# Three weight matrices of a DeepFM kernel laid out in DRAM in runs of 464 and 400 bytes

## Chip, cores and metric

The kernel runs on all 8 cores of one Trainium2 chip, each core on its own eighth of the batch. The metric is the device time of the slowest core in microseconds. Three runs of the kernel before took 980.92, 983.1 and 998.66 us; their median is 983.1 us.

## The reference, cut to what matters

A click model for 16384 examples with 39 fields of 26000 values each. Every field's row of 64 floats is looked up and gated; the rows go through a transform per field (for a factorization term) and, side by side, through three dense layers of 400.

```python
idx = x + OFFSETS[None, :]                       # x: [16384, 39]
sv = sigmoid(sparse_var * 15.0); sv = where(sv > 0.001, sv, 0.0)
embed_x = emb_table[idx] * sv                    # [16384, 39, 64]
trans = einsum('bfi,foi->bfo', embed_x, Wt) + bt
sum_f = trans.sum(axis=1)
fm = 0.5 * sum(sum_f * sum_f - (trans * trans).sum(axis=1), axis=-1, keepdims=True)
lin = lin_table[idx].sum(axis=1) + lin_bias
h = embed_x.reshape(B, -1)                       # [16384, 2496]
for W, b, g, be in ((W1, b1, g1, be1), (W2, b2, g2, be2), (W3, b3, g3, be3)):
    h = relu((h @ W + b) * (BN_INV * g) + be)    # W1: 2496x400, W2 and W3: 400x400
return sigmoid(squeeze(lin + fm + h @ Wout + bout, axis=1))
```

## The kernel before, in words

Each core has 2048 examples, in 16 tiles of 128. The tiles are worked in five groups of 4, 4, 4, 3 and 1 tiles (`GROUP_TILES`). The 39 fields are taken in 20 pairs (the last pair has one field), so there are 5 x 20 = 100 steps; step n is pair k = n % 20 of group g = n // 20.

*The gathers (POOL).* For every step, tile and field of the pair POOL issues one indirect DMA (L224) that fetches 128 rows of 260 bytes (64 floats of the embedding and the linear weight) from `table` into `rows`: 8 gathers in a step of four tiles, 624 in all. At most two gathers are in flight (`IN_FLIGHT = 2`): gather i first waits on the semaphore of its slot (`rows_in`), until gather i - 2 has landed. `rows` has a ring of four steps (`RING = 4`), so that POOL also waits until step n - 4 was transposed (PE) and its linear weights taken (DVE, L374).

*The step's work.* PE transposes the rows of a step (L240), DVE copies and gates them into `xT` (L365), PE multiplies `xT` by the pair's transform (L253, into `q_ps`) and by the pair's rows of W1 (L263, into four banks `h_ps`; in the last group L257); ACT squares `q_ps` (L465) and DVE adds the squares (L413). After a group's 20 steps ACT takes the first layer from `h_ps`; the second and third layers of that group (L284, with W2 and W3) are done in nine jobs, one after every second step of the next group. Those of the last group stand at the very end (L324).

*The weights (SP).* SP's queue first loads the indices (L188), then W1 in ten parts of two pairs each (L195), then W2 and W3 (L200). In each of the 128 partitions W1 takes 20 x 464 floats (`W1W = 464`: the 400 columns of W1 and, between them, the 64 columns of the pair's transform), W2 and W3 take 4 x 400 floats. Parts 0 and 1 of W1 are issued at once. Part i from 2 on is issued when the gathers of step 2(i - 2) have landed (L193), which is four steps ahead of the step that first needs it; W2 and W3 when those of steps 17 and 18 have landed (L199). DVE's `build_wt` (L355) waits for part i of W1 (`w1_in`) ahead of step 2i and copies the transform out of it. The first user of W2 is the first job, after step 21; of W3 the fifth job, after step 29 (`w23_in`).

*The path of the weights in DRAM.* The host lays W1 out as [128, 20, 464] and W2 and W3 as [128, 4, 400], so that what one partition takes in one load is one run: 2 x 464 x 4 = 3712 bytes of W1, 4 x 400 x 4 = 6400 bytes of W2 or W3.

Of the kernel before, what the change touches and what calls it, by code (L numbers as in the profile page):

```python
# [13 lines left out]
P = 128  # L14
# [19 lines left out]
RING = 4  # L34
IN_FLIGHT = 2
W1_PART = 2


CHUNKS = 4
# [28 lines left out]
def step_of(n):  # L68
    return n // PAIRS, n % PAIRS


def gathers_to(n):

    return sum(GROUP_TILES[s // PAIRS] * len(PAIR_FIELDS[s % PAIRS]) for s in range(n + 1))


def landed(slot, gathers):

    return 16 * len(range(slot, gathers, IN_FLIGHT))
# [21 lines left out]
def deepfm(nc, table, rx, field_offsets, consts, w1, w2, w3, out):  # L101
    ctx = ExitStack()
    with ctx:
        def sb(name, shape, dt=F32):
            return ctx.enter_context(nc.sbuf_tensor(name, shape, dt))
# [4 lines left out]
        def sem(name):  # L110
            return ctx.enter_context(nc.semaphore(name))
# [5 lines left out]
        w1_sb = sb("w1_sb", [P, PAIRS, W1W])  # L117
# [37 lines left out]
        const_in = sem("const_in")  # L155
        w1_in = [sem(f"w1_in{i}") for i in range(PAIRS // W1_PART)]
        w23_in = [sem(f"w23_in{i}") for i in range(2)]
# [28 lines left out]
        @block.sync  # L186
        def _(sp):
            sp.dma_start(index[:, :, :].rearrange("p t f -> p (t f)"), rx).then_inc(rx_in, 16)  # L188
            for i in range(PAIRS // W1_PART):
                if i >= 2:  # L190
                    n = W1_PART * (i - 2)
                    for slot in range(IN_FLIGHT):
                        sp.wait_ge(rows_in[slot], landed(slot, gathers_to(n)))  # L193
                ks = slice(W1_PART * i, W1_PART * (i + 1))
                sp.dma_start(w1_sb[:, ks, :], w1[:, ks, :]).then_inc(w1_in[i], 16)  # L195
            for i, (to, w) in enumerate(((w2_sb, w2), (w3_sb, w3))):
                n = PAIRS - 3 + i
                for slot in range(IN_FLIGHT):
                    sp.wait_ge(rows_in[slot], landed(slot, gathers_to(n)))  # L199
                sp.dma_start(to[:, :, :], w).then_inc(w23_in[i], 16)  # L200
            for g in range(GROUPS):
                at, to = P * FIRST_TILE[g], P * FIRST_TILE[g + 1]
                sp.wait_ge(y_taken, JOBS * (g + 1))
                sp.dma_start(out[:, at:to], probs[:, at:to]).then_inc(stored, 16)
            sp.wait_ge(stored, 16 * GROUPS)
# [143 lines left out]
        def _(dve):  # L349
            def build_wt(i):  # L350
                dve.wait_ge(w1_in[i], 16)
                for k in range(W1_PART * i, W1_PART * (i + 1)):
                    for half in range(len(PAIR_FIELDS[k])):
                        at = slice(E * half, E * (half + 1))
                        last = nc.vector.tensor_copy(wt_sb[at, k, at], w1_sb[at, k, S_COL:S_COL + E])  # L355
                    last.then_inc(wt_ready, 1)
# [81 lines left out]
            for n in range(STEPS):  # L438
                g, k = step_of(n)
                if g == 0 and k % W1_PART == 0:  # L440
                    build_wt(k // W1_PART)
# [165 lines left out]
```

## Time and profile before

| | |
|---|---|
| median of three runs | 983.1 us (980.92 to 998.66) |
| the profiled execution | 978.09 us |
| its span (core 7, the slowest) | 976.1 us |
| spans of all cores | 960.2 to 976.1 us |
| PE, POOL, DVE, ACT busy | 67%, 61%, 15%, 11% of the span |
| DMA | 27.98 MB in 22163 packets; 29 GB/s over the span |
| rows, by the gathers | 20.81 MB, 19968 packets |
| indices and weights, by SP's queue | 6.72 MB, 1882 packets |

The span runs from the first to the last instruction of the core; the execution's time has some 2 us around it. A queue q0 is that of the gathers, q1 is SP's, q10 is ACT's. The share of a queue is the time that its packets took, out of the time of 16 DMA engines over the stretch in question: 10% of a stretch of 1 us is 0.1 x 16 x 1 = 1.6 us of engine time. In lists of waits, "issue" means that the engine waited for nothing that the profile shows.

### The profile page before, as it was taken

The page shows a single profiled execution, that of the slowest core. Times are in us where ns is not written, and L with a number is a line of the kernel's source. Part 1 is how long each engine was busy: PE and PEld are TensorE (multiplying, and loading weights), DVE is VectorE, ACT ScalarE, POOL GpSimd, SP SyncE. Part 2 cuts the span into 40 slices and gives each one's busy share as a digit, 9 for nine tenths or more (in the row PEclk, how much of TensorE's full clock was granted, in tenths as well). Part 3 has the DMA queues.
Part 4 walks back from the last instruction along what each step waited for, and adds up shares of the span by engine and source line. Part 5 has one row for each costly group of instructions (what it writes and reads, how often), then busy time and mean ns, then how long its engine had stood idle before and what let it go on. Part 6 is the DMA issues. An engine that isn't in the chain of part 4 may idle for free.

```text
span 976.1 us, 4980 instructions; the slowest of 8 cores (960.2 to 976.1 us)
## 1 busy us (share of the span) xinstructions
PE 649.2 (67%) x1574; PEld 289.4 (30%) x1574; DVE 144.8 (15%) x359; ACT 107.4 (11%) x172; POOL 596.5 (61%) x628
## 2 busy tenths in 40 slices
PE   0555555555676666643978773297677755699898
PEld 0222222222232222211323331143224322344436
DVE  2111111111211111000221100121121100113220
ACT  0000000000210000000121000010021100113222
POOL 5666666565666666665666666566666666566540
PEclk9977777777788878866888787598897986899995
DMA  3111111113111111111111111011111111011100
GB/s 93 43 43 43 43 41 41 39 24 86 24 25 23 24 22 24 25 22 22 20 22 24 23 23 25 19 22 23 21 25 23 22 23 25 18 24 21 20 16 1
DMA packets 22163, 27.98 MB, mean 29 GB/s; under 512 B 10357, under 2 KB 10487, under 8 KB 22138
## 3 DMA queue, kind: packets, MB, share of 16 engines
q0 software_dynamic: 19968, 20.81, 11.4%
q1 hardware_dynamic: 1882, 6.72, 2.2%
q8 instruction: 13, 0.21, 0.1%
q10 hardware_dynamic: 288, 0.15, 0.1%
q14 instruction: 12, 0.10, 0.0%
HBM read 27.62 MB, written 0.01 MB: 28 GB/s over the span
## 4 chain that ended last, share of the span: by engine, by line
DMA 45%; issue 19%; another core or an unknown queue 14%; POOL 11%; PE 9%; DVE 1%; ACT 1%; POOLq 0%; DVEq 0%
DMA rows<-table,index 45%; POOL rows L224 11%; PE y_ps L284 2%; PE h_ps L263 2%; PE h_ps L324 2%; PE q_ps L253 1%; PE h_ps L257 1%; PE x_ps L240 1%; ACT sq L465 0%; DMA index<-rx 0%; PE y_ps L298 0%; POOLq L223 0%; DVE acc L413 0%; PE y_ps L294 0%
## 5 line engine op out<-in xcount | busy, mean ns | idle before, releaser
L224 POOL DMA_INDIRECT rows<-table,index x624 | 596.2, 956 | 348.3 <-DMA rows<-table,index 203.5
L263 PE MATMUL h_ps<-xT,w_sb 128*128 128x512 f32 (+6 forms) x640 | 326.7, 660 | 5.0 <-ACT hA L475 4.9
L240 PE MATMUL x_ps<-const_sb,rows 128*128 128x128 f32 (+1 forms) x320 | 71.9, 352 | 317.8 <-DMA rows<-table,index 260.7
L263 PEld LDWEIGHTS h_ps<-xT,w_sb 128*128 128x128 f32 (+3 forms) x640 | 142.5, 224 | 200.9 <-issue 179.9
L365 DVE TENSOR_SCALAR xT<-x_ps,gate_sb 128x512 f32<-128x512 f32 (+2 forms) x100 | 64.3, 643 | 694.4 <-PE x_ps L240 427.4
L240 PEld LDWEIGHTS x_ps<-const_sb,rows 128*128 128x128 f32 (+1 forms) x320 | 45.6, 175 | 389.5 <-issue 336.9
L253 PE MATMUL q_ps<-xT,wt_sb 128*128 128x512 f32 (+2 forms) x200 | 122.4, 703 | 0.4 <-DVE xT L365 0.4
L465 ACT ACTIVATE sq<-q_ps,const_sb 128x512 f32<-128x512 f32 (+4 forms) x95 | 57.0, 600 | 535.9 <-PE q_ps L253 355.8
L413 DVE TENSOR_TENSOR acc<-acc,sq 128x512 f32<-128x512 f32 (+4 forms) x95 | 55.7, 586 | 107.6 <-ACT sq L465 91.9
L284 PE MATMUL y_ps<-hB,w_sb 128*128 128x512 f32 (+7 forms) x128 | 58.6, 590 | 0.0
L284 PE MATMUL y_ps<-hA,w_sb 128*128 128x512 f32 (+7 forms) x128 | 56.9, 575 | 0.0
L253 PEld LDWEIGHTS q_ps<-xT,wt_sb 128*128 128x128 f32 x200 | 39.7, 246 | 3.9 <-issue 2.9
L284 PEld LDWEIGHTS y_ps<-hB,w_sb 128*128 128x128 f32 (+3 forms) x128 | 22.4, 184 | 33.8 <-issue 32.3
L284 PEld LDWEIGHTS y_ps<-hA,w_sb 128*128 128x128 f32 (+3 forms) x128 | 19.6, 165 | 34.8 <-issue 32.8
L475 ACT ACTIVATE hB<-y_ps,shift_sb,scale_sb 128x512 f32<-128x512 f32 (+3 forms) x16 | 12.0, 749 | 126.3 <-remote 58.8
L257 PE MATMUL h_ps<-w_sb,xT 128*128 128x464 f32 (+1 forms) x40 | 19.3, 563 | 0.9 <-DMA rows<-table,index 0.9
L475 ACT ACTIVATE hA<-y_ps,shift_sb,scale_sb 128x512 f32<-128x512 f32 (+1 forms) x12 | 9.0, 750 | 91.7 <-remote 47.1
L475 ACT ACTIVATE hA<-h_ps,shift_sb,scale_sb 128x512 f32<-128x512 f32 (+4 forms) x22 | 14.5, 669 | 17.1 <-remote 5.8
L374 DVE TENSOR_TENSOR lin_parts<-rows 128x4 f32<-128x4 f32 (+2 forms) x95 | 14.8, 155 | 0.0
L298 PE MATMUL y_ps<-hA,const_sb 128*1 128x512 f32 (+2 forms) x30 | 11.8, 537 | 0.0
L324 PE MATMUL h_ps<-hB,w_sb 128*128 128x128 f32 (+3 forms) x32 | 9.1, 455 | 0.0
L324 PE MATMUL h_ps<-hA,w_sb 128*128 128x128 f32 (+3 forms) x32 | 8.9, 448 | 0.1
(41 smaller groups left out, 70.9 us busy)
## 6 DMA issues: line engine op xcount, KB each, us to landing
rows<-table,index POOLq DMA_INDIRECT x624
w_sb<-w SPq DMA_DIRECT2D x10, 464.0 KB, 3.5
w_sb<-w SPq DMA_DIRECT2D x2, 800.0 KB, 4.4
index<-rx SPq DMA_DIRECT2D x1, 312.0 KB, 3.7
const_sb<-consts ACTq DMA_DIRECT2D x1, 125.5 KB, 5.9
out<-probs SPq DMA_DIRECT2D x3, 2.0 KB
offsets<-field_offsets ACTq DMA_DIRECT2D x1, 19.5 KB, 3.4
out<-probs SPq DMA_DIRECT2D x1, 1.5 KB
```

The source lines that it names most:

```text
L224: pool.indirect_dma_start(rows[:, n % RING, j, EW * half:EW * (half + 1)], None, table, bass.IndirectOffsetOnAxis(ap=index[:, FIRST_TILE[g ...
L240: last = nc.tensor.transpose(x_ps[0:e, P * j:P * (j + 1)], rows[:, n % RING, j, 1:1 + e], identity)
L253: nc.tensor.matmul(q_ps[n % 2][0:e, 0:cols], wt_sb[0:e, k, 0:e], x, start=True, stop=True).then_inc(q_done, 1)
L257: nc.tensor.matmul(h_ps[0][:, 0:W1W], x, w1_sb[0:e, k, :], start=(k == 0), stop=(k == PAIRS - 1)).then_inc(multiplied, 1)
L263: last = nc.tensor.matmul(h_ps[m][0:width, 0:cols], w1_sb[0:e, k, P * m:P * m + width], x, start=(k == 0), stop=(k == PAIRS - 1))
L284: last = nc.tensor.matmul(y_ps[0:width, 0:cols], w[at, kk, cut], h[at, kk, 0:cols], start=(kk == 0), stop=(kk == CHUNKS - 1))
L324: last = nc.tensor.matmul(h_ps[m][0:width, 0:cols], w[at, kk, cut], h[at, kk, 0:cols], start=(kk == 0), stop=(kk == CHUNKS - 1))
L365: nc.vector.tensor_scalar(xT[0:e, n % 2, 0:cols], x_ps[0:e, 0:cols], gate_sb[0:e, k:k + 1], None, ALU.mult).then_inc(x_copied, 1)
L374: nc.vector.tensor_tensor(lin_parts[:, 0:tiles, k:k + 1], rows[:, n % RING, 0:tiles, 0:1], rows[:, n % RING, 0:tiles, PW - 1:PW], ALU.add) ...
L413: nc.vector.tensor_tensor(acc[0:e, g % 2, 0:cols], acc[0:e, g % 2, 0:cols], sq[0:e, n % 2, 0:cols], ALU.add).then_inc(acc_added, 1)
L465: nc.scalar.activation(to, q_ps[n % 2][0:e, 0:cols], ACT.Square, bias=bt_col[0:e, k:k + 1]).then_inc(squared, 1)
L475: return nc.scalar.activation(to, ps[at, 0:cols], ACT.Relu, bias=shift_sb[at, col:col + 1], scale=scale_sb[at, col:col + 1])
```

## The change

The three matrices lie in DRAM in another order. W1 is cut into runs of 116 floats (464 bytes), four for each pair and partition, W2 and W3 into runs of 100 floats (400 bytes), four for each of their four chunks and partition; the partition is now the index next to the last, so that two runs that follow one another in a partition lie 128 runs apart in DRAM. The loads have the same number, order, waits, sizes and places in SBUF; their source patterns walk the runs. What follows them in SBUF is the same as before, and so are all other instructions.

```diff
+W1_RUN = 116
+W23_RUN = 100
...
                 ks = slice(W1_PART * i, W1_PART * (i + 1))
-                sp.dma_start(w1_sb[:, ks, :], w1[:, ks, :]).then_inc(w1_in[i], 16)
+                sp.dma_start(w1_sb[:, ks, :].rearrange("p k (c w) -> p k c w", w=W1_RUN), w1[ks, :, :, :].rearrange("k c p w -> p k c w")).then_inc(w1_in[i], 16)
...
-                sp.dma_start(to[:, :, :], w).then_inc(w23_in[i], 16)
+                sp.dma_start(to[:, :, :].rearrange("p m (c w) -> p m c w", w=W23_RUN), w.rearrange("m c p w -> p m c w")).then_inc(w23_in[i], 16)
...
+    def in_runs(w, run):
+
+        return w.reshape(P, w.shape[1], -1, run).transpose(1, 2, 0, 3)
+
...
-        "w1": w1,
-        "w2": by_chunk(asnp(L0_rec_W2), 0),
-        "w3": by_chunk(asnp(L0_rec_W3), 1),
+        "w1": in_runs(w1, W1_RUN),
+        "w2": in_runs(by_chunk(asnp(L0_rec_W2), 0), W23_RUN),
+        "w3": in_runs(by_chunk(asnp(L0_rec_W3), 1), W23_RUN),
```

## Rows read from the trace of the kernel before

**Rows 1.** The page, the chain that ended last: its shares by engine.

```profile
DMA 45%; issue 19%; another core or an unknown queue 14%; POOL 11%; PE 9%; DVE 1%; ACT 1%; POOLq 0%; DVEq 0%
```

**Rows 2.** Stages, tile rows alone: window, us, then PE, PEld, DVE, POOL busy (count).

```profile
0.00:241.00 241.00, 19.32 (x76) 12.66 (x76) 2.96 (x19) 148.75 (x155) 0.82 0.21 50
241.00:455.00 214.00, 15.21 (x68) 9.92 (x68) 2.65 (x16) 141.86 (x150) 0.80 0.12 24
```

**Rows 3.** Waits of POOL, 0 to 241 us: us in total, times, longest.

```profile
POOL rows L224 <- DMA rows<-table,index: 75.7, 120, 2.9
POOL rows L224 <- issue: 11.3, 34, 2.3
```

**Rows 4.** Waits of POOL, 241 to 455 us.

```profile
POOL rows L224 <- DMA rows<-table,index: 42.3, 80, 1.8
POOL rows L224 <- issue: 30.1, 70, 1.8
```

**Rows 5.** Waits of POOL over the whole span: the ring of rows.

```profile
POOL rows L224 <- DVE lin_parts L374: 20.2, 5, 6.6
```

**Rows 6.** Timeline of POOL around seven loads of W1: the gather that waited longest.

```profile
22.68 0.94 POOL L224 DMA_INDIRECT rows<-table,index  x1 [1.90 <-DMA rows<-table,index]
44.84 0.94 POOL L224 DMA_INDIRECT rows<-table,index  x1 [1.36 <-DMA rows<-table,index]
66.31 0.94 POOL L224 DMA_INDIRECT rows<-table,index  x1 [0.99 <-DMA rows<-table,index]
92.99 0.94 POOL L224 DMA_INDIRECT rows<-table,index  x1 [2.57 <-DMA rows<-table,index]
138.67 1.46 POOL L224 DMA_INDIRECT rows<-table,index  x1 [2.04 <-DMA rows<-table,index]
163.07 0.94 POOL L224 DMA_INDIRECT rows<-table,index  x1 [1.99 <-DMA rows<-table,index]
189.34 1.33 POOL L224 DMA_INDIRECT rows<-table,index  x1 [2.18 <-DMA rows<-table,index]
```

**Rows 7.** The same around the loads of W2 and W3.

```profile
226.43 0.94 POOL L224 DMA_INDIRECT rows<-table,index  x1 [2.93 <-DMA rows<-table,index]
...
239.84 0.94 POOL L224 DMA_INDIRECT rows<-table,index  x1 [2.73 <-DMA rows<-table,index]
```

**Rows 8.** DMA queues, 134 to 140 us, with one load of W1: packets, MB, share.

```profile
q1 hardware_dynamic: 144, 0.48, 25.8%
```

**Rows 9.** DMA queues inside a load of W1, 42.9 to 43.6 us.

```profile
q1 hardware_dynamic: 74, 0.24, 87.2%
```

**Rows 10.** DMA queues inside the load of W2, 224 to 226 us.

```profile
q1 hardware_dynamic: 103, 0.57, 68.6%
```

**Rows 11.** DMA queues, 2.5 to 3 us: indices (q1), and offsets of 156 bytes a packet (q10).

```profile
q1 hardware_dynamic: 64, 0.16, 80.3%
q10 hardware_dynamic: 63, 0.01, 10.3%
```

**Rows 12.** DMA queues of core 4, 1.75 to 1.95 us: the offsets again.

```profile
q10 hardware_dynamic: 62, 0.01, 26.0%
```

**Rows 13.** The page, DMA issues: SP's weights, KB each, us from issue to landing.

```profile
w_sb<-w SPq DMA_DIRECT2D x10, 464.0 KB, 3.5
w_sb<-w SPq DMA_DIRECT2D x2, 800.0 KB, 4.4
```

**Rows 14.** Timeline: what first waits for W1's parts 0 and 7 (DVE) and W2 (PE).

```profile
19.46 0.75 DVE L365 TENSOR_SCALAR xT<-x_ps,gate_sb 128x512 f32<-128x512 f32 x1 [10.05 <-PE x_ps L240]
...
176.51 0.92 DVE L355 COPY wt_sb<-w_sb 64x64 f32<-64x64 f32 x4
...
284.00 3.79 PE L284 MATMUL y_ps<-hA,w_sb 128*128 128x512 f32 x8
```

**Rows 15.** Timeline of SP: the issue of W1's parts 6 and 7, merged, and of W2 and W3.

```profile
111.89 23.43 SPq L195 DMA_DIRECT2D w_sb<-w  x2
...
221.84 13.94 SPq L200 DMA_DIRECT2D w_sb<-w  x2
```

## The prediction

> **What bounds the kernel now.** I read the chain of waits first. The gathers' transfers are 45% of it and POOL's issue of them 11%, PE only 9% [rows 1]: the end is set by how soon one gather can follow another. The stages, cut to the tile that the gathers write, give the pace: 155 gathers in the first 241.0 us and 150 in the next 214.0 us [rows 2]. That is 1.55 us a gather in group 0, the start of the program counted in, and 1.43 us after it. The first stage holds all twelve weight loads, the second holds none.
>
> POOL's list of waits shows where the difference lies. In the first stage POOL was idle 75.7 + 11.3 = 87.0 us, over 154 gaps 0.565 us each [rows 3]; in the second 42.3 + 30.1 = 72.4 us over 150, 0.483 us each [rows 4]. So the loads as they are now cost the gathers about 0.082 x 154 = 12.7 us. The timeline shows how: at each load one gather waits far longer for the gather two before it than the mean 0.48 us of the second stage. At seven of the eight paced loads of W1 the longest wait is 0.99 to 2.57 us, with a mean of 1.86 (at the eighth it does not stand out) [rows 6]; at W2 and W3 it is 2.93 and 2.73 us, mean 2.83 [rows 7]. The weights are not late for anybody: a load of W1 lands 3.5 us after its issue, W2 or W3 after 4.4 us [rows 13], and their readers come much later (below). What a change of the loads does to the time is therefore what it does to gathers that run beside them.
>
> **What the change does to a load.** It removes and adds no instruction on any engine. It cuts the pieces. A load of W1 has 144 packets now [rows 8]; 128 of them are the partitions' runs of 3712 bytes (0.48 MB / 128) and 16 are small, one for each of the 16 DMA engines, so that an engine has 8 runs. After the change each partition takes 2 x 4 runs of 464 bytes: 1024 packets, 64 for an engine. W2 and W3 go from 8 runs of 6400 bytes an engine to 4 x 4 x 8 = 128 of 400 bytes. SP's queue should show about 10 x 1024 + 2 x 2048 = 14336 data packets in place of 1536, with the same bytes.
>
> *Price of a packet.* Inside a load of W1, 74 packets took 87.2% of 16 engines for 0.7 us: 9.77 us, 132 ns each [rows 9]. In the load of W2, 103 packets took 68.6% of 16 x 2 us: 213 ns each [rows 10]. The nearest small packets are the offsets, 156 bytes: 63 took 10.3% of 16 x 0.5 us, 13 ns each [rows 11]. Between 156 and 3712 bytes this makes (132 - 13) / 3556 = 0.0335 ns a byte, so 23 ns for 464 bytes and 21 ns for 400. There may be gaps that the packets' times leave out, but in the same half microsecond the two queues filled 80.3 + 10.3 = 90.6% of the engines with 127 packets, which leaves 0.75 us or 6 ns a packet [rows 11]. So 23 to 29 ns, and 21 to 27 ns; I take the lower ends, since that row's idle time also holds the start of the loads.
>
> *Price of a load.* An engine's work for a load of W1 goes from 8 x 132 = 1.06 us to 64 x 23.3 = 1.49 us, 0.43 us more. For W2 or W3 it goes from 8 x 213 = 1.70 us to 128 x 21.2 = 2.71 us, 1.01 us more. Together 10 x 0.43 + 2 x 1.01 = 6.3 us of each engine (with the 6 ns: 10 x 0.80 + 2 x 1.76 = 11.5 us).
>
> *From the load to the gathers.* That has a price in the trace of before, because the loads have two sizes: 1.70 - 1.06 = 0.64 us more engine time goes with 2.83 - 1.86 = 0.97 us more wait [rows 6, 7]. That is 1.5 us of gather delay for 1 us of load. I take 1.5 x 6.3 = 9.5 us (with the 6 ns 17 us). The floor of this factor is below nothing, as short packets may let gathers pass (second rival).
>
> *From the gathers to the end.* All loads lie in group 0, and POOL's gathers follow one another to the end, so a delay in group 0 is carried through. What could swallow it is POOL's wait for the ring of rows, 20.2 us in five places [rows 5]: there PE's side was behind and a later gather costs nothing. PE starts later by the same delay, since it waits for those gathers, so I count none of it; if all of it counted, the cost would be 0.
>
> **What is hidden and stays so.** Part 7 of W1 is issued at 111.89 + 23.43 = 135.3 us [rows 15] and DVE first needs it at 176.51 us [rows 14]: 41 us, of which the load uses 3.5. W2 is issued at 221.8 us and first used at 284.0 us [rows 14, 15]: 62 us. Part 0 must be there before DVE's copy at 19.46 us [rows 14], and SP issues it in the first microseconds. None of these covers is used up unless a load grows some tenfold. Behind a late part on DVE would stand the copy into `xT`, then PE and the ring, but that needs loads of 40 us. SP's own issue may take longer; nothing but later loads is queued behind it until the first result of 490 us on.
>
> **The sum.** The profiled execution took 978.09 us for a span of 976.1 us. 978.1 + 9.5 = 987.6 us, rounded to 988. The median of the three runs, 983.1 us, lies 0.5% above the profiled execution, so the forecast is one of a cost near 1% from either. With the bounds of the packet and of the ring the likeliest case itself reaches from 978 (all of it swallowed) to 995 us. A measurement of this kernel tells about 2% from no change, that is 19.6 us.
>
> **The page that speaks against it.** The rows put 13 ns on a packet of 156 bytes and show no surcharge for a small one [rows 11]. The Trainium skill, "DMA: Bandwidth & Descriptors", section Specifications, says that 512 bytes is the least for the full rate and that below it the engine reads, modifies and writes. All new runs are below that. If that doubled a packet (an estimate: 46 and 42 ns), the load's work would be 2.98 and 5.43 us, 26.7 us more in all, and by the same factor 40 us: 1018 us. The trace so far does not bear it out, but its small packets came once, at the start, with no gather beside them.
>
> **Rivals.**
> *Slower: the runs come one by one and hold the gathers.* Place: SP's queue during each load. Nothing in the trace shows SP's queue feeding more than the engines could take. The fastest feed of any queue is 62 packets in 0.2 us on core 4, 3.2 ns a packet for the whole core [rows 12], that is 51 ns for each of 16 engines. If feeding goes at that rate, a load of W1 lasts 1024 x 3.2 = 3.3 us and W2 6.6 us; that is 10 x 2.2 + 2 x 4.9 = 32 us more, 1010 us if the gathers wait just as long and 1026 us by the factor 1.5. It decides from a packet price p with 1.5 x (896 p - 14.0 us) = 19.6 us, p = 30 ns. For it: gathers do wait as long as a load lasts [rows 6, 7]. Against: that feed was a queue of tiny packets and perhaps not at its limit, and engines that wait for packets have time for gathers. Chance 0.22, with a surcharge on small packets counted in here.
>
> *Faster, but within 2%: gathers slip between short runs.* Today a gather meets runs of 132 to 213 ns; if it had to wait for one of 23 ns only, most of the present cost would go: up to 12.7 us [rows 3, 4], 965 us. For it: the offsets and the indices ran through the engines side by side, 63 and 64 packets in half a microsecond [rows 11]. Against: waits of 2 us beside a load with 1.06 us of work for an engine look like waiting for the whole load, not for one run. Chance 0.13. The Trainium skill, same page, section "Queues, rings and completion order", says that an engine changes queues at packet borders; by that rule this rival would hold if each run is a packet of its own.
>
> *The change does not do what it says.* The queue might join runs again, or the gathers not notice: 978 to 983 us. Against: in DRAM a partition's runs lie 128 runs apart. Chance 0.05.
>
> **How the numbers follow.** The forecast has 0.60: 988 us. The interleaving rival ends at 965, the slower one between about 1000 and 1026. I put the range at 966 to 1018 us: it holds the forecast's own 978 to 995, the third rival, most of the interleaving one and some two thirds of the slower one. Faster by over 2% needs more than the loads cost today, so only scatter is left: 0.03. Slower by over 2% is the first rival: 0.22. Within 2%: 0.75.
>
> **What would show it.** Right: about 14300 data packets of SP's queue with a time near 23 ns; loads of W1 longer by under 1 us, W2 and W3 by 1 to 2 us; longest waits of POOL near 2.5 us at W1 and 4.3 us at W2 and W3; idle time of POOL in group 0 up by about 10 us, and the later stages as long as before. Wrong: landing times of 6 us and more with waits that grow with them (slower rival); longest waits under 1 us at the loads (interleaving); DVE waiting for `w1_in` (cover gone).

## The result and the profile after

The changed kernel takes 985.55 us in the median of 22 runs (979.07 to 1005.91), the kernel before 981.44 us in the median of 22 runs beside them (974.35 to 1002.68). The ratio is 1.0059, with a 95% interval of 1.0035 to 1.0083: slower by 5.8 us, with 3.4 to 8.1 us inside the interval. In some executions the cores of one die, sometimes of both, run at a lower granted clock and take some per cent longer; medians hold these runs, ratios leave them out. The spans of the profiled execution are 959.7 to 982.7 us; core 1 is the slowest here, core 7 was it before.

The page of the changed kernel: SP's queue (packets, MB, share of 16 engines), the chain by engine, and SP's issues of weights (KB each, us to landing):

```profile
q1 hardware_dynamic: 14682, 6.72, 2.8%
...
DMA 32%; another core or an unknown queue 27%; PE 17%; issue 12%; POOL 8%; DVE 2%; ACT 1%; POOLq 0%; DVEq 0%; ACTq 0%
...
w_sb<-w SPq DMA_DIRECT2D x10, 464.0 KB, 4.1
w_sb<-w SPq DMA_DIRECT2D x2, 800.0 KB, 5.9
```

The same 6.72 MB go in 14682 packets in place of 1882. SP's queue had 2.2% of 16 engines over 976.1 us, 21.5 us for each engine; it has 2.8% of 982.7 us now, 27.5 us. A load lands 0.6 us (W1) and 1.5 us (W2, W3) later than before [rows 13]. The chain differs from [rows 1] mainly in what cannot be named ("another core or an unknown queue"), and it is another core's chain, so I read no cause from it.

The queues inside a load of W1 (142.5 to 143.5 us, first row) and of W2 (227 to 229 us, second row), for [rows 9] and [rows 10]:

```profile
q1 hardware_dynamic: 614, 0.28, 98.9%
...
q1 hardware_dynamic: 1223, 0.49, 104.0%
```

614 packets took 98.9% of 16 us, 25.8 ns each; 1223 took 104% of 32 us, 27.2 ns each (records of a packet can overlap). The engines are full: 614 packets in 1 us are 1.6 ns a packet for the core, so at this size SP's queue feeds them as fast as they take it.

POOL's waits in the first stage (two rows, to 247 us, where group 0 ends here) and in the next (two rows, to 463 us), and the stages by gathers, for [rows 2 to 4]:

```profile
POOL rows L228 <- DMA rows<-table,index: 81.5, 125, 3.1
POOL rows L228 <- issue: 10.6, 31, 2.3
...
POOL rows L228 <- DMA rows<-table,index: 39.7, 72, 2.2
POOL rows L228 <- issue: 28.2, 73, 1.9
...
0.00:247.00 247.00, 19.10 (x76) 12.53 (x76) 3.04 (x19) 148.81 (x157) 0.81 0.23 49
247.00:463.00 216.00, 16.48 (x76) 10.81 (x76) 2.81 (x18) 140.73 (x148) 0.82 0.12 23
```

In group 0 POOL is idle 92.1 us over 156 gaps, 0.590 us each where it was 0.565; behind it 67.9 us over 148 gathers, 0.459 us where it was 0.483. Group 0 lost 0.025 x 156 = 3.9 us. The second stage has 0.024 x 148 = 3.6 us less idle time than before, which would make up for it, but these are two different cores. All eight cores of the two profiled executions tell more. From the first gather to the 157th, the first one of group 1, they took 238.5 us before and 241.9 us now (medians of the eight); the next 156 gathers took 224.2 and 224.1 us, the 156 behind them 227.6 and 227.9 us. So 3.4 us are lost in group 0 and nothing behind it: the place is the forecast one.

What the timeline shows of POOL at the loads is less plain. The longest waits at the seven loads of W1 of [rows 6] and at W2 and W3, and the second longest at the third of the seven:

```profile
24.88 0.94 POOL L228 DMA_INDIRECT rows<-table,index  x1 [1.74 <-DMA rows<-table,index]
48.06 0.94 POOL L228 DMA_INDIRECT rows<-table,index  x1 [1.67 <-DMA rows<-table,index]
69.94 0.94 POOL L228 DMA_INDIRECT rows<-table,index  x1 [1.53 <-DMA rows<-table,index]
72.01 0.94 POOL L228 DMA_INDIRECT rows<-table,index  x1 [1.13 <-DMA rows<-table,index]
97.54 0.94 POOL L228 DMA_INDIRECT rows<-table,index  x1 [2.79 <-DMA rows<-table,index]
144.73 0.94 POOL L228 DMA_INDIRECT rows<-table,index  x1 [1.54 <-DMA rows<-table,index]
167.86 0.94 POOL L228 DMA_INDIRECT rows<-table,index  x1 [1.33 <-DMA rows<-table,index]
193.63 0.94 POOL L228 DMA_INDIRECT rows<-table,index  x1 [1.79 <-DMA rows<-table,index]
231.49 0.94 POOL L228 DMA_INDIRECT rows<-table,index  x1 [2.89 <-DMA rows<-table,index]
245.50 0.94 POOL L228 DMA_INDIRECT rows<-table,index  x1 [3.08 <-DMA rows<-table,index]
```

The mean of the seven (without the row at 72.01 us) is 1.77 us, against 1.86 us in [rows 6]; at W2 and W3 it is 2.99 us, against 2.83 us in [rows 7]. At the eighth load of W1, which did not stand out before, it is 1.66 us, against 0.82 us. With that one the means are 1.76 and 1.73 us: the longest wait did not grow with the load. The rows at 69.94 and 72.01 us show what did: a second gather that waits 1.13 us beside the same load. This holds over all eight cores, for the gathers that start within 9 us of a load's issue: at W1 the longest wait went from 1.76 to 1.81 us in the mean and the second longest from 0.59 to 0.82 us, at W2 and W3 from 2.50 to 2.62 and from 0.98 to 1.22 us.

### The profile page after: what moved, and what is told of

Read it like the earlier page. It is cut to its first block, busy times and chain, and to the rows that moved or that the text cites. A ratio compares the mean times of both kernels' runs of the same rounds, so it can differ in the third digit from the quotient of the medians.

```text
span 982.7 us, 4980 instructions; the slowest of 8 cores (959.7 to 982.7 us)
## 1 busy us (share of the span) xinstructions
PE 636.7 (65%) x1574; PEld 285.2 (29%) x1574; DVE 144.8 (15%) x359; ACT 107.4 (11%) x172; POOL 595.9 (61%) x628
## 3 DMA queue, kind: packets, MB, share of 16 engines
q0 software_dynamic: 19968, 20.81, 11.4%
q1 hardware_dynamic: 14682, 6.72, 2.8%
## 4 chain that ended last, share of the span: by engine, by line
DMA 32%; another core or an unknown queue 27%; PE 17%; issue 12%; POOL 8%; DVE 2%; ACT 1%; POOLq 0%; DVEq 0%; ACTq 0%
DMA rows<-table,index 31%; POOL rows L228 8%; PE h_ps L267 6%; PE y_ps L288 4%; PE q_ps L257 3%; PE h_ps L328 2%; PE x_ps L244 2%; DVE acc L417 1%; PE h_ps L261 1%; PE y_ps L302 1%; ACT sq L469 1%; DVE xT L369 1%; DMA index<-rx 0%; PE y_ps L298 0%
## 5 line engine op out<-in xcount | busy, mean ns | idle before, releaser
L267 PE MATMUL h_ps<-xT,w_sb 128*128 128x512 f32 (+6 forms) x640 | 317.6, 645 | 0.5 <-ACT hA L479 0.5
L267 PEld LDWEIGHTS h_ps<-xT,w_sb 128*128 128x128 f32 (+3 forms) x640 | 139.2, 218 | 189.9 <-issue 174.7
L288 PEld LDWEIGHTS y_ps<-hB,w_sb 128*128 128x128 f32 (+3 forms) x128 | 21.6, 178 | 32.8 <-issue 30.8
L479 ACT ACTIVATE hA<-h_ps,shift_sb,scale_sb 128x512 f32<-128x512 f32 (+4 forms) x22 | 14.5, 669 | 15.0 <-PE h_ps L267 6.4
```

Of the source, the lines that this page charges most:

```text
L267: last = nc.tensor.matmul(h_ps[m][0:width, 0:cols], w1_sb[0:e, k, P * m:P * m + width], x, start=(k == 0), stop=(k == PAIRS - 1))
L288: last = nc.tensor.matmul(y_ps[0:width, 0:cols], w[at, kk, cut], h[at, kk, 0:cols], start=(kk == 0), stop=(kk == CHUNKS - 1))
L479: return nc.scalar.activation(to, ps[at, 0:cols], ACT.Relu, bias=shift_sb[at, col:col + 1], scale=scale_sb[at, col:col + 1])
```

## Experiments

Ratios are to the kernel before on the same chip in the same set; the changed kernel has its ratio from its own set and was not run beside the others. "Engine time" is the share of SP's queue times the span, for one of 16 engines.

**Runs of half and of a quarter of the length, and the order alone.** The first three kernels are the changed one with other constants:

```diff
-W1_RUN = 116
-W23_RUN = 100
+W1_RUN = 58      # second kernel: 29, third kernel: 464
+W23_RUN = 50     # second kernel: 25, third kernel: 400
```

> The changed kernel with runs half as long: 232 bytes of W1, 200 of W2 and W3, so 128 and 256 packets for a DMA engine in a load in place of 64 and 128. Theory of engine time: a packet costs 8 ns and its bytes, about 16 and 15 ns here, so that a load has 2.1 us of W1 and 3.9 us of W2 or W3 for each engine (1.66 and 3.1 us with the runs of the changed kernel, 1.16 and 1.95 us before). In all 28.6 us against 15.5 us before; at the 0.8 us of end per us of engine time that the change showed (5.8 us for 7.2 us) about 10 us over the kernel before, 1.010. Theory of a surcharge for every packet under 512 bytes, whatever its number: the same time as the changed kernel per packet, so 26 ns kept, 128 packets, 3.3 us a load, 35 us more in all and 1.03. Theory of interleaving: finer runs let gathers pass, at most the 1.006 of the changed kernel.

> Runs of 116 and 100 bytes, 256 and 512 packets for an engine in a load. Engine time: packets of some 12 ns, loads of 3.1 us (W1) and 6.0 us (W2, W3), 43 us in all against 15.5 us before; by 0.8 that is 22 us over the kernel before, 1.022. If SP's queue feeds packets at no more than the 1.6 ns a packet for the core that the changed kernel shows, a load of W1 takes 4096 x 1.6 = 6.6 us and W2 or W3 13 us, some 75 us more, and the time depends on whether gathers pass: 1.00 if they do, 1.06 if they don't. Surcharge of 26 ns kept: loads of 6.7 and 13.3 us, 1.07. Interleaving: at most 1.006.

> The new order in DRAM (the partition next to the last) with long runs: one run of 1856 bytes for each pair of W1 and one of 1600 bytes for each chunk of W2 and W3, 16 and 32 packets for an engine. Engine time: packets of 77 and 67 ns, loads of 1.23 and 2.15 us against 1.16 and 1.95 us, 1 us more in all: 1.001. If it is the order in DRAM and not the length of the runs that costs, 1.006 as in the changed kernel.

**The same engine time with long runs.** The kernel before with padding at the end of every run:

```diff
-        w1_sb = sb("w1_sb", [P, PAIRS, W1W])
+        w1_sb = sb("w1_sb", [P, PAIRS, W1W + W1_PAD])        # W1_PAD = 208
-        w2_sb = sb("w2_sb", [P, CHUNKS, H])
+        w2_sb = sb("w2_sb", [P, CHUNKS, H + W23_PAD])        # W23_PAD = 232, w3_sb too
...
-        "w1": w1,
+        "w1": padded(w1, W1_PAD),
```

> The kernel before, with the order and the long runs of before, but every run made longer by padding that nobody reads: 5376 bytes for W1 and 10112 bytes for W2 and W3, 8 packets for an engine as before. A packet should take some 205 and 380 ns, a load 1.65 and 3.05 us of engine time, as with the short runs of the changed kernel. Engine time: the same cost as the change, 1.006 (1.003 to 1.009). If the number of packets costs something of its own (their feeding, a surcharge for small ones, the reads of many short runs in DRAM), less than that, down to 1.000.

SP's queue on the pages of the four, in this order (packets, MB, share), with the landing of W1 and of W2 and W3:

```profile
q1 hardware_dynamic: 29018, 6.72, 3.6%
w_sb<-w SPq DMA_DIRECT2D x10, 464.0 KB, 4.4
w_sb<-w SPq DMA_DIRECT2D x2, 800.0 KB, 6.5
```
```profile
q1 hardware_dynamic: 57690, 6.72, 5.8%
w_sb<-w SPq DMA_DIRECT2D x10, 464.0 KB, 6.0
w_sb<-w SPq DMA_DIRECT2D x2, 800.0 KB, 9.2
```
```profile
q1 hardware_dynamic: 3930, 6.72, 2.3%
```
```profile
q1 hardware_dynamic: 1882, 9.80, 3.1%
```

| kernel | packets | engine time, us | ratio, 95% interval | us over before | per us of engine time added |
|---|---|---|---|---|---|
| before | 1882 | 21.5 | 1 | | |
| order alone, long runs | 3930 | 22.6 | 0.9992 (0.9965 to 1.0018) | -0.8 | |
| changed: 464 and 400 bytes | 14682 | 27.5 | 1.0059 (1.0035 to 1.0083) | 5.8 | 0.97 |
| padded, long runs | 1882 | 30.8 | 1.0077 (1.0049 to 1.0104) | 7.6 | 0.8 |
| 232 and 200 bytes | 29018 | 35.5 | 1.0040 (1.0014 to 1.0065) | 3.9 | 0.3 |
| 116 and 100 bytes | 57690 | 57.8 | 1.0148 (1.0103 to 1.0193) | 14.6 | 0.4 |

The order in DRAM costs nothing that shows: 0.2% at most. The padded kernel has the 1882 packets of before and is slower all the same: engine time beside the gathers costs, without any short run. (It also moves more bytes, 9.80 MB; the changed kernel does not, so bytes are not what costs there.) The engine time of short runs was 35.5 us where 21.5 + 13.1 = 34.6 were expected, and 57.8 where 49 were, but its price fell: 3.9 us where about 10 were expected, 14.6 where 22 were. The theory of a price by engine time alone does not hold for the shorter runs; that they let gathers through in part would fit, but is not shown by itself. A packet of 26 ns whatever its size would have made 1.03 and 1.07: that falls.

The profiled executions, all of one chip, show the same in group 0. From the first gather to the 157th the eight cores took, in the median, 242.7 us with the order alone, 250.9 us padded, 247.5 us with 232 and 200 bytes and 256.3 us with 116 and 100. The next 156 gathers took 228 to 229 us in all four.

**Runs of 16 bytes** (both constants at 4), to push this to the end.

> Runs of 16 bytes in all three matrices: 1856 packets for an engine in a load of W1, 3200 in one of W2 or W3. At some 9 ns a packet a load of W1 has 17 us of engine time, W2 or W3 29 us, 225 us in all against 15.5 us before. The loads still land ahead of their readers (41 us of room for W1, 62 for W2). If gathers are held until the engine is through with a load, as at 3712 bytes a run, the end is later by 0.8 x 210 = 165 us: 1.17. If a gather passes between short runs and only its own packets are slowed, it loses a few tenths of a us beside a load: 225 us hold some 150 gathers, so up to 0.2 x 150 = 30 us: 1.01 to 1.03. The runs of 116 bytes (14 us for 36 us of engine time) lie between the two, at 0.4, which would give 84 us or 1.085.

Its four runs took 1171.35 to 1203.65 us. The fastest is the one to compare: 185 us or 1.19 times over the kernel before (985.99 us, the median of five). Its page, its waits of POOL in the first 440 us, and the gathers by stage (the first two beside loads, the third behind them, the fourth all of group 0):

```profile
q1 hardware_dynamic: 399706, 6.72, 19.4%
w_sb<-w SPq DMA_DIRECT2D x10, 464.0 KB, 26.5
w_sb<-w SPq DMA_DIRECT2D x2, 800.0 KB, 48.8
```
```profile
POOL rows L228 <- DMA rows<-table,index: 252.5, 145, 5.7
POOL rows L228 <- issue: 12.4, 33, 2.3
```
```profile
10.00:100.00 90.00, 3.26 (x12) 2.14 (x12) 0.51 (x3) 28.28 (x30) 0.85 0.74 30
345.00:420.00 75.00, 3.83 (x16) 2.38 (x16) 0.63 (x4) 21.68 (x23) 0.65 0.85 31
460.00:600.00 140.00, 9.21 (x44) 6.24 (x44) 1.57 (x10) 86.38 (x91) 0.78 0.14 22
0.00:440.00 440.00, 23.39 (x88) 15.24 (x88) 3.49 (x22) 170.09 (x179) 0.70 0.63 29
```

POOL is idle 264.9 us over 178 gaps, 1.49 us each; at the 0.483 us of [rows 4] that is 179 us too much, of which the kernel before had 12.7 us already. So 166 us, most of the 185, are gathers that wait. DVE waited 21.3 us for the first part of W1, but then sat idle for PE, so this cost nothing:

```profile
29.43 0.81 DVE L359 COPY wt_sb<-w_sb 64x64 f32<-64x64 f32 x4 [21.31 <-DMA w_sb<-w]
35.60 0.75 DVE L369 TENSOR_SCALAR xT<-x_ps,gate_sb 128x512 f32<-128x512 f32 x1 [5.36 <-PE x_ps L244]
```

The first two stages show a pace of 3.0 and 3.3 us a gather beside a load, the third 1.54 us without one. The gathers are not held to the end of a load of 26 us, and they don't pass freely either: each costs about twice its time. So beside very short runs a us of load costs about half a us. The total came out above the 1.17 of the holding theory, but not for its reason, since the loads also last longer than their 17 and 29 us.

**Fewer, longer loads.** `W1_PART` sets how many pairs of W1 one load brings; the three kernels are before with 10, changed with 10, and before with 4. A fourth has 10 and issues W2 and W3 at the start too:

```diff
-W1_PART = 2
+W1_PART = 10     # or 4
...
-                n = PAIRS - 3 + i                                           # fourth kernel only
-                for slot in range(IN_FLIGHT):
-                    sp.wait_ge(rows_in[slot], landed(slot, gathers_to(n)))
```

> The kernel before with W1 in two loads of ten pairs in place of ten loads of two pairs; both are issued at the start, and W2 and W3 as before. The same bytes and about the same engine time for W1, 11.6 us. Theory of a bounded hold: a gather beside a busy queue loses some 3 us of round trip at most, so that gathers beside a long load go on at 2.9 us each (the runs of 16 bytes) in place of 1.41, and a us of load costs 0.5 us where it costs up to 1 us in loads of one or two us. W1 then costs 0.51 x 11.6 = 6 us in place of some 12 us (the delays of the gathers around its loads before): 0.994. Linear theory: a us of engine time costs the same wherever it lies, 1.000. Risk on the other side: the first gathers and the constants wait behind the long queue and PE starts late, up to 1.006.

> The changed kernel with W1 in two loads. Bounded hold: W1's engine time is 16.6 us here, at 0.51 us each 2.5 us more than with the long runs of the run beside it; W2 and W3 some 1.5 to 2 us more, as in the changed kernel: 0.994 + 0.004 = 0.998. Linear theory with the changed kernel's cost: 1.006. If the short runs' extra time is engine time that runs beside gathers, the difference to the long runs is 0.3 to 0.5%; if it were a price for each load, it would be a fifth of the change's.

> The kernel before with W1 in five loads of four pairs, 2.3 us of engine time each, two of them at the start. Bounded hold: 0.51 x 4.6 us at the start and some 1.5 to 2 us for each of three later loads (as for loads of that engine time in the run with 232-byte runs), 7 to 8 us in place of 12: 0.996. Linear theory: 1.000.

> W1 in two loads of ten pairs, and W2 and W3 issued right behind them at the start, without their waits for gathers (which only paced them; nothing else uses their room). Bounded hold: all 15.5 us of the loads' engine time lie in one stretch beside the first gathers, at 0.5 us each some 8 us, where the loads of before cost some 17 us and the run with two loads of W1 about 4 us less than that: 0.993 to 0.994, 2 to 3 us better than with W2 and W3 in their places. Linear theory: the same as that run, 0.996. Other side: the queue at the start delays the constants and the first rows so that PE starts late, 0.997 or more.

| kernel | loads of W1 | ratio, 95% interval |
|---|---|---|
| before, parts of 10 | 2 | 0.9959 (0.9937 to 0.9981) |
| changed, parts of 10 | 2 | 0.9974 (0.9944 to 1.0004) |
| before, parts of 4 | 5 | 0.9978 (0.9958 to 0.9998) |
| parts of 10, W2 and W3 at the start | 2 | 0.9969 (0.9932 to 1.0005) |

The first is faster than both kernels of the case, by 0.4% against the one before; the linear theory's 1.000 lies outside its interval. But the reason that I gave falls. Its timeline of POOL at the start:

```profile
6.34 0.94 POOL L224 DMA_INDIRECT rows<-table,index  x1 [0.27 <-issue]
14.22 0.94 POOL L224 DMA_INDIRECT rows<-table,index  x1 [6.93 <-DMA rows<-table,index]
15.43 0.94 POOL L224 DMA_INDIRECT rows<-table,index  x1 [0.27 <-issue]
21.22 0.94 POOL L224 DMA_INDIRECT rows<-table,index  x1 [4.85 <-DMA rows<-table,index]
```

A gather waited 6.93 us, the next but one 4.85 us: beside long runs a gather is held for as long as a load goes on, not for 3 us at most. The packets in the trace say so too. Those of the first two gathers ran between 10 and 14.5 us, as the first load came to its end, those of the next two between 18 and 21 us, as the second did. What would fit the gain is a price for each load beside its engine time: eight loads fewer gave 0.41% of 987 us, 4.0 us, and five fewer 2.2 us (0.2 to 4.1), some 0.5 us a load. That is worked out behind the fact and was not tried by itself, and the traces don't show it: group 0 took 241.9 us with two loads of W1 and 240.9 us with five (medians of the eight cores). Where the gain arises stays open. With W2 and W3 at the start there was no further gain that can be told from none. The short runs with parts of 10 can't be told from the long ones, but this tests little: W1 went in packets of 1856 bytes there (last section).

**Three gathers in flight** (`IN_FLIGHT = 3` in either kernel).

> The kernel before with three gathers in flight in place of two. Theory: the kernel's pace is half a gather's round trip (1.38 us a gather), and a load costs because a gather held up holds the gather two places later. With three in flight POOL's own issue is the floor, 0.94 us and some 0.27 us of start, 1.21 us a gather, or some 755 us for 624 gathers, unless PE takes over (649 us busy at the clock granted now; 11 to 12 us a step at 1.2 GHz against 9.7 us of gathers): 0.88 to 0.95 of the time. Rival: the round trip grows with the gathers in flight (they share the engines), and the pace stays: 0.99 to 1.01.

> The changed kernel with three gathers in flight. If the short runs cost by lengthening the round trip of the gathers that they meet, a third gather in flight hides most of it, and this run is within 0.3% of the run with long runs and three in flight. If they take away engine time that the gathers need, or anything else that a third gather does not cover, the difference of 0.6% stays.

The medians are 995.46 and 1000.53 us against 987.36 us. In every run of either, cores 4 to 7 took far longer than cores 0 to 3 (in the profiled executions 967.3 and 976.7 us against 835.0 and 836.8 us in the median, at granted clocks near 0.8 against 0.85), so I give no ratio for the whole chip and read cores 0 to 3. Over the six runs of each kernel their mean span is 834.0 us with long runs, where two gathers in flight gave some 977 us, and 838.4 us with short runs. The difference is 4.4 us, with a standard error of about 1 us, or 0.5%: most of the 5.8 us with two in flight. This speaks against the first theory of the second kernel: a third gather in flight does not hide most of the cost. The waits of POOL in the kernel with long runs, on core 0 (two rows) and on core 5 (two rows):

```profile
POOL rows L224 <- issue: 168.7, 539, 1.7
POOL rows L224 <- DMA rows<-table,index: 31.2, 75, 1.9
...
POOL rows L224 <- issue: 221.6, 587, 7.6
POOL rows L224 <- DVE lin_parts L374: 107.2, 15, 12.8
```

On core 0 POOL's waits for gathers fall to 31.2 us over the whole span: most of the round trip is covered. On core 5 POOL waits 107.2 us for the ring of rows instead, so the side of PE and DVE has become the bound there.

## Why the prediction came out as it did

The forecast was 988 us, 9.5 us over before and within 2%; measured were 985.55 us and 5.8 us (3.4 to 8.1). That the totals lie only 2.5 us apart is partly luck: the sum started from the profiled execution, 978.1 us, which is 3.3 us under the median of before beside the changed kernel, and added 3.7 us too much.

- *The bound, and where the change acts.* Held. The runs with the changed kernel's order and long runs (0.9992) and with long runs and more engine time (1.0077) show that the order does not cost and that engine time beside gathers does, and in the changed kernel the extra time lies in group 0 on the eight cores. That it is engine time alone is not shown: at 232 bytes a us of it costs less than half.
- *Price of a packet.* 23 to 29 ns and 21 to 27 ns were forecast, and the lower ends taken; inside a load 25.8 and 27.2 ns are measured, 11% and 28% over those. But the inside of a load is its fast part. [rows 8] have a whole load of W1 in the kernel before: 25.8% of 16 x 6 us is 24.8 us, 1.55 us for an engine, where the prediction put 1.06. The load of W2 in the kernel before (222 to 228 us), then one of W1 (139 to 147 us) and that of W2 (225 to 232 us) in the changed kernel:

```profile
q1 hardware_dynamic: 144, 0.82, 42.3%
q1 hardware_dynamic: 1040, 0.48, 23.7%
q1 hardware_dynamic: 2064, 0.82, 48.2%
```

For an engine these are 2.54, 1.90 and 3.37 us, where 1.70, 1.49 and 2.71 were put.
- *A surcharge under 512 bytes.* The Trainium skill, "DMA: Bandwidth & Descriptors", section Specifications, puts the least size for the full rate at 512 bytes, with a read-modify-write below it. These loads don't show a step there. Over all packets of a size in the traces, 16 bytes took 9.2 ns (19.4% of 16 x 1188.1 us for 399706 packets), 116 bytes 15.5, 232 bytes 19.2, 464 bytes 30.0, 1856 bytes 101 and 3712 bytes 193 ns; a straight line from the first to the last has 14, 20, 32 and 101 ns between them. Short packets cost by a fixed share of some 8 to 9 ns each.
- *Price of the loads.* 6.3 us of engine time more were forecast, 6.0 us are measured (27.5 - 21.5, from rounded shares; the packets of all eight cores give 5.8). The agreement is partly luck, since the loads before and after were both put too low by a fifth to a third.
- *From the load to the gathers.* This step was mis-sized. The factor 1.5 came from the longest wait at each load, two loads of W2 and W3 against seven of W1, over engine times from the inside of the loads. Measured is 5.8 / 6.0, about 1, with 0.6 to 1.35 by the interval; the padded kernel gives 0.8. With whole loads the divisor 0.64 us becomes 2.54 - 1.55 = 0.99 us, and the same 0.97 us of wait make a factor of 1.0. The sign that I had named for it failed as well: the longest waits were to go to about 2.5 and 4.3 us, and they are 1.77 and 2.99 us. The cost is spread over more gathers of a load: it is the second longest wait that grew.
- *Into the end.* The stages behind group 0 took as long as before on the eight cores, so what group 0 lost was carried through. Whether some of it was swallowed at the ring of rows at the end can't be seen at this size.
- *The cover.* It held: on the slowest core no wait of DVE or PE for W1, W2 or W3 shows, and landing grew by 0.6 and 1.5 us only. One row was misread: the DVE line at 19.46 us [rows 14] is the copy into `xT`, which waits for PE. DVE's copy out of part 0 of W1 stands at 8.59 us in the kernel before and at 9.63 us in the changed one, so the room for part 0 was far smaller than was read. It is harmless, as DVE is idle some 10 us behind that copy; on five other cores of the changed kernel DVE waits 0.3 to 0.7 us for it.
- *Slower rival (fed packet by packet).* It fell: SP's queue feeds a packet every 1.6 ns, twice as fast as the row of core 4 on which the rival rested.
- *Interleaving rival.* It did not decide at 464 bytes. Its mechanism would fit the shorter runs in part: 0.3 and 0.4 us for a us of engine time at 232 and 116 bytes. The rule of the Trainium skill that an engine changes queues at packet borders (same page, "Queues, rings and completion order") would let a gather pass after one run. At 16 bytes the gathers still need 3.0 to 3.3 us each in place of 1.54. A gather has only 16 packets of 2080 bytes and 16 small ones in the trace (19968 packets for 624 gathers), so what holds it there is more than the one run of 9.2 ns ahead of a packet. Which part of their way it is stays open.

Open, too, is how much of the fall of the price at 232 bytes comes from the length of the run and how much from the length of the load. The padded kernel speaks for the run: its loads take an engine 2.3 us (W1) and 3.6 us (W2, W3), those with 232 and 200 bytes 2.5 and 4.8 us, and it lost more in group 0, 250.9 against 247.5 us.

## What to carry to other kernels

A load off the critical path can cost through the transfers beside it: price it by the DMA engines' time, packets times a fixed few ns plus bytes, over whole loads and not over their fast part, and ask whose round trip runs meanwhile. Runs under 512 bytes were no cliff here; going from 3712 to 464 bytes took the engines' time for the weights from 21.5 to 27.5 us, and the end moved by about that much, 0.6%; with still shorter runs a us of engine time cost less. A factor between engine time and delay is better read from sums of idle time over a stage than from the longest wait at each event: the kernel before lost 12.7 us of idle time to 10 x 1.55 + 2 x 2.54 = 20.6 us of loads [rows 3, 4, 8], 0.6 us for one, and by that 6.0 us more of loads cost an estimated 3.7 us, near the 3.4 us that group 0 lost.

## What the hardware showed beyond what I expected

Runs can share a packet: in the changed kernel with W1 in two loads SP's queue shows 6874 packets, not the 14336 runs and the small ones; 4096 of them have the 400 bytes of W2 and W3, and 2560 have 1856 bytes, which is W1's 10240 runs of 464 bytes, four to a packet. With W1 in ten loads each run was a packet.

A gather beside a queue of 16-byte runs takes about twice its quiet time, in loads of 26.5 and of 48.8 us alike, while beside 18560-byte runs a gather waited 6.93 us.
